# Attention probabilities transposed by DMA instead of TensorE, with a chained row minimum and single query weight loads

### What does this kernel compute?

```python
# x: (2, 4096, 4096); 32 query heads, 8 key/value heads, head size 128
q, k = _rope(x @ wq), _rope(x @ wk);  v = x @ wv
scores = jnp.einsum('bqhgd,bshd->bhgqs', qg, k) * sm_scale
allowed = (j <= i) & (j > i - 1024)
attn = jax.nn.softmax(jnp.where(allowed, scores, neg), axis=-1)
out = jnp.einsum('bhgqs,bshd->bqhgd', attn, v).reshape(B, S, 4096)
x = _layernorm(x + out @ wo)
# out2 = x @ W.T + b + the LoRA term of the rank that a gate picks
x = _layernorm(x + out2)
```

### What does the change do?

The probabilities go from `p_buf` to `pt_buf` by a transposing DMA from SBUF to SBUF on the SyncE queue, one of 128x1152 for each step; the nine TensorE transposes and VectorE's copy out of PSUM are gone. Scores now wait for the exponential of two steps earlier. There are four probability buffers instead of two. Queries are rotated to negative values and the masks have the opposite sign, so the row minimum replaces the maximum: the second reduction starts from the first one's result and gives the bias of the exponential directly. Scaling lags by two steps. Each query weight is loaded once and used for both halves of the tokens (32 loads instead of 64). ScalarE copies a query piece once instead of three times, and GpSimd makes the half swap in its multiplications (three instead of two, two of them on 64 partitions). Seven query pieces run ahead of the loop instead of five.

```diff
@@ tensor_program
             def scores(i):
-                if i >= 2:
-                    t.wait_ge(s_tcp, i - 1)
+                if i >= 2:
+                    t.wait_ge(s_exp, i - 1)
...
-            def p_transposes(i):
-                bs = 3 * (i % 2)
-                t.wait_ge(s_pn, i + 1)
-                for j in range(9):
-                    mm = t.transpose(PSb[:, bs * 1024 + j * 128:bs * 1024 + (j + 1) * 128],
-                                     p_buf(i)[:, j * 128:(j + 1) * 128], c_id[:, :])
-                mm.then_inc(s_tr, 1)
-
             def av(u, j0):
                 if j0 == 0:
-                    t.wait_ge(s_tcp, G * (u + 1))
+                    for g in range(G):
+                        t.wait_ge(s_pt[g], 16 * (u + 1))
...
                 scores(i)
                 if g == 0 and u >= 2:
+                    av(u - 2, 3)
+                if g == 1 and u >= 2:
                     av(u - 2, 6)
-                if g > 0 and more:
-                    q_mm(n, 4 + 8 * (g - 1) + 4, 4 + 8 * (g - 1) + 8)
-                if i >= 1:
-                    p_transposes(i - 1)
...
+                if n < 64:
+                    q_mm(n, (0, 7, 14, 25)[g], (7, 14, 25, 32)[g])
+                if g == 3 and u >= 1:
+                    av(u - 1, 0)
@@ scalar_program
-                a.wait_ge(s_nm, i + 1)
-                if i >= 2:
-                    a.wait_ge(s_tr, i - 1)
-                a.activation(p_buf(i), PS[:, bs * 512:bs * 512 + KW], AF.Exp,
-                             bias=nm[:, i % 2:i % 2 + 1], accum_out=sums[:, i % 2:i % 2 + 1]).then_inc(s_exp, 1)
+                a.wait_ge(s_mm, i + 1)
+                if u >= 1:
+                    a.wait_ge(s_pt[g], 16 * u)
+                a.activation(p_buf(i), PS[:, bs * 512:bs * 512 + KW], AF.Exp, scale=-1.0,
+                             bias=rowmin[:, g:g + 1], accum_out=sums[:, g:g + 1]).then_inc(s_exp, 1)
@@ vector_program
+            def p_scale(i):
+                g = i % G
+                v.wait_ge(s_rcp, i + 1)
+                v.tensor_scalar_mul(p_buf(i), p_buf(i), rcp[:, g:g + 1]).then_inc(s_pn, 1)
+
+            def p_rcp(i):
+                g = i % G
+                v.wait_ge(s_exp, i + 1)
+                if i >= G:
+                    v.wait_ge(s_pn, i - G + 1)
+                v.reciprocal(rcp[:, g:g + 1], sums[:, g:g + 1]).then_inc(s_rcp, 1)
...
-                v.tensor_tensor_reduce(edge, edge, c_me.rearrange("p (e c) -> p e c", e=2), 1.0, -3.0e38,
-                                       ALU.add, ALU.max, m[:, 0:1]).then_inc(s_mx, 1)
-                v.tensor_tensor_reduce(mid, mid, c_mm[:, sg * 128:sg * 128 + 896], 1.0, -3.0e38,
-                                       ALU.add, ALU.max, m[:, 1:2]).then_inc(s_mx, 1)
-                v.tensor_scalar(nm[:, i % 2:i % 2 + 1], m[:, 0:1], m[:, 1:2], -1.0,
-                                ALU.max, ALU.mult).then_inc(s_nm, 1)
-                if i >= 1:
-                    p_copy(i - 1)
-                v.wait_ge(s_exp, i + 1)
-                v.reciprocal(rcp[:, i % 2:i % 2 + 1], sums[:, i % 2:i % 2 + 1]).then_inc(s_rcp, 1)
-                v.tensor_scalar_mul(p_buf(i), p_buf(i), rcp[:, i % 2:i % 2 + 1]).then_inc(s_pn, 1)
+                v.tensor_tensor_reduce(edge, edge, c_me.rearrange("p (e c) -> p e c", e=2), 1.0, 3.0e38,
+                                       ALU.add, ALU.min, me[:, g:g + 1]).then_inc(s_me, 1)
+                if i >= 2:
+                    p_scale(i - 2)
+                v.wait_ge(s_me, i + 1)
+                v.tensor_tensor_reduce(mid, mid, c_mm[:, sg * 128:sg * 128 + 896], 1.0, me[:, g:g + 1],
+                                       ALU.add, ALU.min, rowmin[:, g:g + 1]).then_inc(s_mm, 1)
+                if i >= 1:
+                    p_rcp(i - 1)
@@ gpsimd_program
-                p.tensor_mul(qsw, qsw, qsin[:, c0:c0 + 512]).then_inc(s_qmul, 1)
-                p.tensor_mul(qraw, qraw, qcos[:, c0:c0 + 512]).then_inc(s_qmul, 1)
+                p.tensor_mul(swp[0:64, :], raw[64:128, :], qsin[64:128, c]).then_inc(s_qmul, 1)
+                p.tensor_mul(swp[64:128, :], raw[0:64, :], qsin[0:64, c]).then_inc(s_qmul, 1)
+                p.tensor_mul(raw, raw, qcos[:, c]).then_inc(s_qmul, 1)
...
-            for q in range(4):
+            for q in range(3):
                 load(("wo", 0, q), wo_r[0][:, q * PC:(q + 1) * PC])
...
+            p.wait_ge(s_pn, NS)
+            load(("wo", 0, 3), wo_r[0][:, 3 * PC:4 * PC])
@@ sync_program
+            for i in range(NS):
+                u, g = divmod(i, G)
+                s.wait_ge(s_pn, i + 1)
+                if g == 0 and u >= 2:
+                    s.wait_ge(s_avm, u - 1)
+                dst = pt_buf(u).rearrange("p (j g q) -> p j g q", g=G, q=128)[:, :, g, :]
+                s.dma_start_transpose(out=dst, in_=p_buf(i)).then_inc(s_pt[g], 16)
```

More of the change, by code:

```diff
@@ L21 @@
 SM = HD ** -0.5
-NEG = -1.0e30
+BIG = 1.0e30
+QLEAD = 7
 OB, NT = D // 512, OWN // 128
@@ L51, in piece_of @@
     if what == "wq":
-        return (8, 9, 11)[key[1] % 3]
+        return 15 if key[1] == 2 else 8 + (key[1] % 2 if key[1] < 2 else (key[1] + 1) % 2)
     if what == "xr":
@@ L62, in load_values @@
     keys += [("x", g, q) for g in (2, 3) for q in range(4)] + [("wk", 1, h) for h in range(8)]
-    keys += [("wv", 1, j, q) for j in (0, 1) for q in range(4)] + [("wq", n) for n in range(64)]
+    keys += [("wv", 1, j, q) for j in (0, 1) for q in range(4)] + [("wq", m) for m in range(HQ)]
     keys += [("wo", ob, q) for ob in range(OB) for q in range(4)] + [("xr", t) for t in range(NT)]
@@ L73, with q_bank, q_pieces_with @@
 LANDED = load_values()
+Q_ORDER = ((0, 0), (1, 0), (0, 1), (1, 1), (2, 0), (3, 0), (2, 1), (3, 1))
 def q_piece_of(n):
-    return n // 8, (n % 8) // 4, n % 4
+    return (n // 8,) + Q_ORDER[n % 8]
+def q_bank(n):
+    return 6 if n >= QLEAD else 1 + n
+def q_pieces_with(m):
+    return 8 * (m // G) + (3, 4, 7, 8)[m % G]
 def build_program():
@@ L97, in build_program @@
     sin_k = din("sin_k", (128, EXT))
+    cos_q = din("cos_q", (128, OWN))
     sin_q = din("sin_q", (128, OWN))
@@ L113, in build_program @@
         c_gb = E(nc.sbuf_tensor("c_gb", [128, NG], F32))
[L114 to L117, removed]
+        sums = E(nc.sbuf_tensor("sums", [128, 4], F32))
+        rcp = E(nc.sbuf_tensor("rcp", [128, 4], F32))
+        me = E(nc.sbuf_tensor("me", [128, 4], F32))
+        rowmin = E(nc.sbuf_tensor("rowmin", [128, 4], F32))
         stats = E(nc.sbuf_tensor("stats", [128, NT * 6 * OB], F32))
@@ L151, in build_program, with q_raw, q_swap, q_rot @@
         qcos, qsin = piece(10, OWN), piece(10, OWN, OWN)
-        qraw, qsw = piece(10, 512, 2 * OWN), piece(10, 512, 2 * OWN + 512)
-        def pt_buf(u):
[L155 to L162, removed]
+        def q_raw(n):
+            return piece(10, 512, 2 * OWN + (n % 2) * 1024)
+        def q_swap(n):
+            return piece(10, 512, 2 * OWN + (n % 2) * 1024 + 512)
+        def q_rot(hk, half, g):
+            o = 11 * PC + ((2 * hk + half) % 3) * 2048 + g * 512
+            return RX[:, o:o + 512]
+        def p_buf(i):
+            o = 11 * PC + 6144 + (i % 4) * KW
+            return RX[:, o:o + KW]
+        def pt_buf(u):
+            o = 11 * PC + 6144 + 4 * KW + (u % 2) * 9 * 512
+            return RX[:, o:o + 9 * 512]
         AG = R0[:, 8 * PC:8 * PC + DC * AGW]
@@ L179, in build_program @@
         s_q, s_qev, s_qmul, s_qrot = sem("q_piece"), sem("q_copied"), sem("q_muls"), sem("q_rotated")
-        s_sc, s_mx, s_nm, s_exp = sem("scores"), sem("maxed"), sem("neg_max"), sem("exped")
-        s_rcp, s_pn, s_tr, s_tcp = sem("sum_rcp"), sem("p_scaled"), sem("p_transposed"), sem("p_copied")
+        s_sc, s_me, s_mm, s_exp = sem("scores"), sem("edge_min"), sem("row_min"), sem("exped")
+        s_rcp, s_pn, s_pt = sem("sum_rcp"), sem("p_scaled"), [sem("p_transposed%d" % i) for i in range(G)]
         s_avm, s_av = sem("av_done"), sem("av_copied")
@@ L223, in q_mm @@
             def q_mm(n, k0, k1):
-                _, half, _ = q_piece_of(n)
-                bk = 6 if n >= 5 else 3 + n
+                hk, g, half = q_piece_of(n)
+                m = hk * G + g
                 if k0 == 0:
-                    landed(("wq", n))
-                    if n >= 6:
-                        t.wait_ge(s_qev, 3 * n)
+                    landed(("wq", m))
+                    if n > QLEAD:
+                        t.wait_ge(s_qev, n)
                 for kc in range(k0, k1):
                     x0 = (0 if half == 0 else 4) * PC + kc * 512
-                    mm = t.matmul(bank(bk), piece(piece_of(("wq", n)), 128, kc * 128),
+                    mm = t.matmul(bank(q_bank(n)), piece(piece_of(("wq", m)), 128, kc * 128),
                                   RX[:, x0:x0 + 512], start=(kc == 0), stop=(kc == DC - 1))
@@ L241, in scores @@
                 if i % (4 * G) == 0:
-                    t.wait_ge(s_qrot, 4 * (u // 4 + 1))
```

(119 more changed lines are left out.)

### Where does the old version spend its time?

The page is one execution under the profiler, slowest core; times in us unless marked ns, Lnnn a source line. Parts: engine busy times, 40 slices in busy tenths (PEclk is TensorE's granted clock), DMA queues, the critical chain, the costliest instruction groups (busy, mean ns, idle before and its releaser), DMA issues.

```text
span 2623.0 us, 33507 instructions; the slowest of 8 cores (2616.2 to 2623.0 us)
## 1 busy us (share of the span) xinstructions
PE 2305.7 (88%) x12424; PEld 1059.7 (40%) x12424; DVE 1136.4 (43%) x2602; ACT 515.9 (20%) x826; POOL 364.5 (14%) x402
## 2 busy tenths in 40 slices
PE   4899999988877888788888875899999999999998
PEld 1344444433333333333333332344444454444443
DVE  0220230057777777777777777321212352112114
ACT  0000000134434444444444443100000000000002
POOL 2000100132222222222222221000000000000000
PEclk8899999999999999999999997899999999999999
DMA  9784982464334333333333218733455432544446
GB/s 153 128 121 72 157 130 42 69 94 64 58 57 65 65 54 60 65 65 53 61 65 65 51 31 142 124 64 64 76 89 93 66 62 41 88 72 66 66 65 257
DMA packets 54430, 215.12 MB, mean 82 GB/s; under 512 B 3960, under 2 KB 5632, under 8 KB 53248
## 3 DMA queue, kind: packets, MB, share of 16 engines
q0 software_dynamic: 52832, 196.17, 46.6%
q1 hardware_dynamic: 1440, 16.81, 1.5%
HBM read 392.35 MB, written 16.78 MB: 156 GB/s over the span
## 4 chain that ended last, share of the span: by engine, by line
PE 54%; DVE 20%; issue 14%; ACT 8%; DMA 2%; DVEq 1%; another core or an unknown queue 0%; ACTq 0%; POOL 0%; POOLq 0%
PE PS L311 17%; PE PS L353 17%; DVE PS L497 10%; PE PS L213 8%; PE PS L218 8%; ACT RX L429 8%; DVE PS L495 4%; DVE nm L502 2%; DVE rcp L507 2%; DMA RX<-wk_l 2%; PE PS L232 1%; DVE RX L509 1%; DVE mx L497 1%; DVE mx L495 1%; PE PS L362 1%
## 5 line engine op out<-in xcount | busy, mean ns | idle before, releaser
L232 PE MATMUL PS<-RX 128*128 128x512 bf16 x2048 | 512.2, 381 | 10.0 <-ACT RX L410 8.9
L353 PE MATMUL PS<-RX,KVD 128*128 128x512 bf16 x2048 | 452.6, 379 | 0.0
L311 PE MATMUL PS<-RX,KVD 128*128 128x512 bf16 x2048 | 444.9, 380 | 0.9 <-ACT KVD L416 0.9
L429 ACT ACTIVATE RX<-PS,nm 128x1152 bf16<-128x1152 f32 x256 | 312.4, 1220 | 652.2 <-DVE nm L502 652.2
L518 DVE TENSOR_TENSOR RX<-PS,RX 128x512 bf16<-128x512 f32 x128 | 88.5, 692 | 666.9 <-PE PS L311 333.6
L311 PEld LDWEIGHTS PS<-RX,KVD 128*128 128x128 bf16 x2048 | 200.2, 98 | 243.5 <-issue 4.3
L353 PEld LDWEIGHTS PS<-RX,KVD 128*128 128x128 bf16 x2048 | 199.2, 98 | 240.9
L497 DVE CUSTOM_DVE_ANT_0 PS<-PS,MISC 128x896 f32<-128x896 f32 x256 | 289.3, 1130 | 0.0
L213 PE MATMUL PS<-RX 128*128 128x512 bf16 x1024 | 235.1, 394 | 49.8 <-DMA RX<-x_g 28.7
L255 PE MATMUL PS<-c_id,RX 128*128 128x128 bf16 x2304 | 175.6, 223 | 104.9 <-DVE RX L509 98.3
L232 PEld LDWEIGHTS PS<-RX 128*128 128x128 bf16 x2048 | 181.4, 98 | 186.1 <-issue 21.8
(11 more groups left out here) (70 smaller groups left out, 1315.0 us busy)
## 6 DMA issues: line engine op xcount, KB each, us to landing
RX<-wq_l POOLq DMA_DIRECT2D x64, 1024.0 KB, 8.7
RX<-wo_r POOLq DMA_DIRECT2D x32, 1024.0 KB, 18.5
RX<-W_r POOLq DMA_DIRECT2D x32, 1024.0 KB, 19.8
RX<-wk_l POOLq DMA_DIRECT2D x16, 1024.0 KB, 43.3
RX<-x_g POOLq DMA_DIRECT2D x16, 1024.0 KB, 24.6
RX<-wv_r POOLq DMA_DIRECT2D x16, 1024.0 KB, 11.1
y<-RX SPq DMA_DIRECT2D x8, 2048.0 KB, 6.3
RX<-x_t POOLq DMA_DIRECT2D x8, 1024.0 KB, 50.0
```

The source lines that it names most:

```text
L232: mm = t.matmul(bank(bk), piece(piece_of(("wq", n)), 128, kc * 128), RX[:, x0:x0 + 512], start=(kc == 0), stop=(kc == DC - 1))
L311: mm = t.matmul(bank(n % 4), d_of(c, tl), RX[:, w0 + c * 512:w0 + (c + 1) * 512], start=(c == 0), stop=(c == DC - 1))
L353: t.matmul(bank(n % 4), d_of(c, tl), RX[:, w0 + c * 512:w0 + (c + 1) * 512], start=(c == 0), stop=False)
L429: a.activation(p_buf(i), PS[:, bs * 512:bs * 512 + KW], AF.Exp, bias=nm[:, i % 2:i % 2 + 1], accum_out=sums[:, i % 2:i % 2 + 1]).then_inc( ...
```

### What were the times without the change?

| | |
|---|---|
| time, median of 3 runs | 2649.69 us (2625.35 to 2821.12) |
| the profiled execution's own time | 2624.53 us |
| its span, slowest core | 2623.0 us |
| busy in the span: PE / DVE / ACT / POOL | 88% / 43% / 20% / 14% |
| busy from 1100 to 1200 us: PE / DVE / ACT / POOL | 80% / 73% / 43% / 25% |
| exponential, 128x1152, ScalarE, mean of one | 1220 ns |
| query weight loads, 1024 KB each in SBUF | 64, median 8.7 us from issue to landing |

### Did it help?

The kernel now needs 10.0% less time.

The changed kernel takes 0.8998 of the time before (95% interval 0.8965 to 0.9031): 2364.74 us median against 2637.85 us, of four executions each.

A forecast was written before the change was run, and what follows sets the result against it. A loop of dependences through DVE and ACT sets the 4.35 us step; cut, PE leads at 3.05 us. About 330 us less over 256 steps, 5 to 10 us given back, from 2625 us: about 2305, predicted 2310 us, 2230 to 2520.

The forecast's parts named there:

- PE and DVE fall to 2.8 and 2.6 us a step, PE leads: Attention loop: PE drops from 3.5 to 2.8 us a step, DVE from 3.2 to some 2.6 with gaps; PE leads.
- 3.05 us a step, about 330 us in all: Attention loop: with order waits and GpSimd beside DVE, 3.05 us a step, 1.3 us less in each of 256 steps.
- The halved loads end no wait now: Query weight loads: halving them frees DMA time but ends no wait, so no gain was counted.
- The delayed last piece may give back 5 to 10 us: First output weights: delaying their last piece may cost 5 to 10 us of the gain.
- A transposition needs 1.7 us by bytes, and four buffers let it land up to 7 us later: Transposing DMA in the loop: 0.59 MB needs 1.7 us, under a 3 us step; landing about 7 us after issue suffices.
- The prediction's rival: Transposing DMA works in small pieces, 5 us or more each, sets the step; kernel near 2800 us or later; slower 0.24.

### Why was the prediction right in direction, near in size, and wrong on the loads?

**The main cause.** The change shortened the attention loop from 1115 to 843 us, and that is the whole gain of 260 us. Before, one turn through VectorE, ScalarE and back took 4.19 us undisturbed and no engine was full; VectorE waited for the exponential of its own step and did the next step's reductions only after the scaling. What the change takes out of that turn is this wait, by the scaling that lags two steps, and the combining instruction. The transposes and the copy were not in it, as VectorE's line of time in the kernel before shows (one turn is 1100.27 to 1104.46 us):

```profile
1101.98 0.21 DVE L502 TENSOR_SCALAR nm<-mx 128x1 f32<-128x1 f32 x1 [0.17 <-DVE mx L497]
1102.11 0.75 DVE L484 COPY RX<-PS 128x1152 bf16<-128x1152 bf16 x1
...
1103.76 0.16 DVE L507 RECIPROCAL rcp<-sums 128x1 f32<-128x1 f32 x1 [0.90 <-ACT RX L429]
1104.03 0.52 DVE L509 TENSOR_SCALAR RX<-RX,rcp 128x1152 bf16<-128x1152 bf16 x1
1104.46 0.42 DVE L495 CUSTOM_DVE_ANT_0 PS<-PS,MISC 128x256 f32<-128x256 f32 x1
```

After the copy VectorE still stands idle for 0.90 us until ScalarE is done, and from 640 to 1160 us the first reduction never waits for the scores. What the transposing DMA does is to lower the floor on which the step comes to rest once the turn is cut, TensorE's work above all. The step then ends on TensorE: without query weight loads beside it, it took 2.71 us with TensorE 99 to 100% busy, and without any transposition 2.69 us. So the loop could have lost (4.37 - 2.71) x 256, or 425 us. It lost 272 us, because the transpositions collide with the big loads. The loop took 843 us as it is, 745 us without the 29 query weight loads in it, and 680 us with all loads but no transposition; the whole kernel gained 94 and 146 us by this.

**"PE and DVE fall to 2.8 and 2.6 us a step, PE leads": right.** TensorE was full wherever nothing disturbed it, at 2.71 us a step, and VectorE was busy 78% of that, 2.1 us without its gaps. How the gain divides is only in part shown. With nine idle transposes given back to TensorE for each step, and the turn cut all the same, the kernel took 2434.72 us, 68 us more by the ratios, and the step was 3.33 us against 4.37 us before and 3.08 us after. So the larger part of the gain needs no lighter TensorE. Collisions hide a part of the transposes' price here, as they take 0.67 us and the step grew by 0.25 us. The chained minimum alone (the second reduction goes on from the first, and the combining instruction is gone), in the kernel before, gave 18 us. That most of the rest comes from the lagging scaling follows from the turn above and by subtraction; neither it nor the end of the copy nor the scores' earlier start was run by itself.

**"3.05 us a step, about 330 us in all": the step was 3.29 us over the loop, and the sum was 60 us too high.** From 640 to 1160 us the step was 3.08 us, but that the forecast meets this stretch is partly luck. The prediction put 0.25 us a step over TensorE's 2.8 us down to order waits and to GpSimd working beside VectorE. Neither shows: in the kernel without loads in the loop GpSimd does the same arithmetic, and the step was 2.71 us. What stands in the place of this term is collisions, and they are larger: of the loop's 843 us, 680 us are left without any transposition, 98 us go with the 29 query weight loads, and the other 65 us are mostly the stall behind the eleven loads at the loop's end (without the query weight loads ScalarE still waited for three transpositions, 67 us in all). That is 163 us, or 0.64 us a step on top of 2.66 us, where the prediction had 0.25 us on top of 2.8 us.

**"The halved loads end no wait now": the step that failed.** That fits the kernel before, where no engine waits for a DMA in the loop, but it was carried over to the kernel after. There the loads matter: with each weight loaded for both halves of the tokens again the kernel took 94 us more, over a third of the whole gain. The halving protects the transpositions.

**"The delayed last piece may give back 5 to 10 us": the wrong loads were watched.** For the piece itself no wait shows: the output projection starts 10.6 us after the last exponential, against 9.3 us before, and its matmuls wait for no weights. But three output weight loads and eight residual loads are issued at 1283 us, while 26 steps are still to come. The three transpositions behind them took 70 us. TensorE stood still and its granted clock fell to 0.50, the lower level of 1.2 GHz. With only the residual loads moved behind the loop, the stall was 21 us and the kernel took 2347.02 us, 18 to 24 us less.

**"A transposition needs 1.7 us by bytes, and four buffers let it land up to 7 us later": right only while it is alone.** Alone it lands in 3.2 us and its queue takes 1.29 us, well within the 7 us of the forecast. The bytes were the wrong measure beside a load: from 1290 to 1338 us the DMA engines moved 2144 packets of the loads and 2143 of the transpositions, one to one, although the former are 3.9 KB and the latter 252 bytes. The transposition's 1152 packets and more then take 26 us, nearly ten steps. The Trainium skill, "DMA: Bandwidth & Descriptors", section "Queues, rings and completion order", says that each DMA engine goes round its queues packet by packet; the trace agrees, with 2144 to 2143 in its own count of packets. The prediction's rival (a transposition slower than a step) names the right mechanism, small pieces, but it holds only beside loads, not always.

### What carries over to other kernels?

When a dependence moves from an engine to a DMA, look at what else the DMA engines carry in that stretch, and count packets and not bytes: here a transfer in packets of 252 bytes beside one in packets of 3.9 KB got half the turns and a fifteenth of the bytes. Loads that no one waited for before can then set the pace, so cut them, or place them where no such DMA is waited for. A burst was the dearest: the eleven loads at the end of the loop cost it some 6 us each (65 us), the 29 spread ones 3.4 us each (98 us). And an undisturbed step in the trace (here 2.71 us) tells what the loop is worth once the collisions are gone.

### What did the runs show of the hardware that was not expected?

- The transposing DMA of 128x1152 bf16 from SBUF to SBUF took its queue 1.29 us and landed in 3.2 us undisturbed. From 1180 to 1200 us it moved 2.17 MB in 61.9% of 20 us, so about 175 GB/s while busy. The Trainium skill, "Advanced Engine Details and Errata", section "X-Bar Transpose (TRN2)", expects 350 to 400 GB/s; this trace shows about half, for a destination in nine pieces of 256 bytes for each partition; other layouts were not run.
- One 1 MB load in the loop (2.1 MB read, by the 67 MB less that the changed kernel reads with 32 loads fewer) costs 3.0 to 3.3 us of the kernel's time, whether 29 are taken away or 31 added.
- GpSimd's share grew from 25% to 42% beside VectorE, and VectorE's scaling took 655 ns in the mean, against 679 ns before: no cost of the larger share shows. The larger reduction took 1150 ns against 1130 ns, but it took 1159 ns in the kernel before with the chained minimum alone, so this goes with the chained form.
